# Last-tile rotations moved ahead of the last second layer, and two gate products moved from the fourth attention batch to the third, in an attention and mixture-of-experts block

**Trace summary.** The page is one execution under the profiler, slowest core; times in us unless marked ns, Lnnn a source line. Parts: engine busy times, 40 slices in busy tenths (PEclk is TensorE's granted clock), DMA queues, the critical chain, the costliest instruction groups (busy, mean ns, idle before and its releaser), DMA issues.

```text
span 403.0 us, 6897 instructions
## 1 busy us (share of the span) xinstructions
PE 299.3 (74%) x2343; PEld 237.2 (59%) x2343; DVE 282.4 (70%) x589; ACT 248.5 (62%) x394; POOL 240.2 (60%) x266
## 2 busy tenths in 40 slices
PE   1274589968676768776699996999999999995000
PEld 0152357857465656665566874678888888884000
DVE  3896952798479964686443568989898988973057
ACT  3288435776487675864653674799788888880000
POOL 7017685478765997988989770005455455466840
PEclk9996957898898886999899998999999999999555
DMA  7959439683500056100004126114455464311353
GB/s 168 173 145 235 112 104 160 130 108 98 145 0 7 2 161 180 38 29 31 28 34 136 42 60 158 53 52 132 123 138 165 119 151 131 85 41 46 87 156 104
DMA packets 46098, 40.99 MB, mean 102 GB/s; under 512 B 6000, under 2 KB 39265, under 8 KB 46064
## 3 DMA queue, kind: packets, MB, share of 16 engines
q1 hardware_dynamic: 35198, 30.51, 30.5%
q10 hardware_dynamic: 7922, 3.97, 6.1%
q0 software_dynamic: 2944, 6.08, 4.5%
HBM read 18.12 MB, written 12.14 MB: 75 GB/s over the span
## 4 chain that ended last, share of the span: by engine, by line
PE 38%; POOL 7%; DVE 7%; issue 4%; ACT 4%; DMA 3%; SPq 2%; DVEq 0%; POOLq 0%; ACTq 0%
POOL p L606 4%; PE ps L1053 3%; PE ps L1054 3%; PE ps L1055 3%; PE ps L1080 3%; PE ps L1036 3%; PE ps L1038 3%; PE ps L1037 3%; PE ps L1002 2%; DMA hidl<-expert_rows 2%; PE ps L865 1%; POOL slot_rows L587 1%; DVE back L1885 1%; SPq L303 1%; PE ps L806 1%
## 5 line engine op out<-in xcount | busy, mean ns | idle before, releaser
L644 POOL DMA_INDIRECT expert_rows<-yo,xt x60 | 58.5, 975 | 77.5 <-DVE yo L1846 66.8
L606 POOL TENSOR_TENSOR p<-pe,p 128x512 f16<-128x512 f32 x64 | 73.6, 1168 | 12.6 <-ACT pe L1306 6.7
L1591 DVE TENSOR_REDUCE nm<-ps 128x4 f32<-128x512 f32 x64 | 42.7, 687 | 28.8 <-PE ps L738 28.5
L1306 ACT ACTIVATE pe<-ps,small 128x512 f32<-128x512 f32 x64 | 44.0, 688 | 26.4 <-PE ps L764 26.1
L1306 ACT ACTIVATE p<-ps,small 128x512 f16<-128x512 f32 x64 | 44.0, 688 | 0.0
L1865 DVE TENSOR_TENSOR hidl<-ps,hidh 128x1024 fp32r<-128x1024 f32 x30 | 36.5, 1219 | 8.3 <-ACT hidh L1378 8.3
L735 PE MATMUL ps<-bs,identh 128*128 128x512 bf16 x64 | 28.6, 447 | 18.4 <-DVE nm L1591 10.4
L759 PE MATMUL ps<-idr,bt_r 128*128 128x256 f32 x128 | 36.8, 371 | 5.0 <-DMA q_even<-mvz 2.8
L1375 ACT ACTIVATE ps<-ps,bias 128x512 f32<-128x512 f32 x60 | 37.3, 661 | 0.7 <-PE ps L1038 0.5
L587 POOL DMA_INDIRECT slot_rows<-zst,rt_room x32 | 32.0, 999 | 8.7 <-issue 6.9
L1661 DVE TENSOR_REDUCE ot<-ps 64x72 f32<-64x216 f32 x64 | 24.2, 378 | 17.1 <-PE ps L782 16.6
(11 more groups left out here) (306 smaller groups left out, 832.3 us busy)
## 6 DMA issues: line engine op xcount, KB each, us to landing
wr<-in_w_cat SPq DMA_DIRECT2D x15, 512.0 KB, 3.7
slot_rows<-lin_t ACTq DMA_DIRECT2D x15, 258.0 KB, 6.4
xt<-slot_rows SPq DMA_DIRECT2D x15, 258.0 KB, 3.4
k<-ks SPq DMA_DIRECT2D x18, 128.0 KB, 2.4
q_even<-qz SPq DMA_DIRECT2D x6, 256.0 KB, 4.2
q_odd<-qz SPq DMA_DIRECT2D x6, 256.0 KB, 5.7
q_even<-qz SPq DMA_DIRECT2D x12, 128.0 KB, 2.4
q_odd<-qz SPq DMA_DIRECT2D x12, 128.0 KB, 3.1
```

The costliest lines, as they stand in the source:

```text
L606: nc.gpsimd.tensor_tensor(p2[:, n % 2, c], pe[:, n % 2, c], p1[:, n % 2, c], ALU.subtract).then_inc(s["p2_done"], 1)
L644: nc.gpsimd.indirect_dma_start(expert_rows, bass.IndirectOffsetOnAxis(ap=xt_i[:, t % XRING, i, P:P + 1], axis=0), yo[:, t % YRING, i, :], ...
L1306: A(buf[:, n % 2, g * 512:(g + 1) * 512].rearrange("p (i a c) -> p i a c", a=2, c=BQ), src, ACT.Exp, bias=small[:, 1:2]).then_inc(s[done], 1)
L1591: V.tensor_reduce(nm[:, h % 2, 4 * g:4 * g + 4, i4], ps[:, g, :].rearrange("p (i c) -> p i c", c=P), AX.X, ALU.max, negate=True).then_inc( ...
```

**Timings so far.**

| | before |
|---|---|
| median of 3 runs (lowest to highest) | 405.18 us (404.32 to 405.48) |
| the profiled execution's own time | 404.78 us |
| its span | 403.0 us |
| PE busy, share of the span | 299.3 us, 74% |
| DVE busy | 282.4 us, 70% |
| ACT busy | 248.5 us, 62% |
| POOL busy | 240.2 us, 60% |

**Task.**

```python
h = _layernorm(x, ln_g, ln_b)
lin_out = _linear_attention(...)                 # no window
win_out = _window_attention(..., rel_bias)       # 16 heads, window of 65
gate_in = jnp.concatenate([lin_out, win_out, h], axis=-1)
gate = jax.nn.sigmoid(jnp.maximum(gate_in @ wg1 + bg1, 0.0) @ wg2 + bg2)
out = gate * lin_out + (1.0 - gate) * win_out
return out @ wo + bo + x
...
tw, ti = jax.lax.top_k(logits, K)                # 2 of 8 experts per token
h = jax.nn.gelu(jnp.einsum('bsd,edf->besf', xn, w1) + b1[None, :, None, :], approximate=False)
eo = jnp.einsum('besf,efd->besd', h, w2) + b2[None, :, None, :]
moe = jnp.einsum('besd,bse->bsd', eo, wdense)
rot = expm(gens[0]); rot = rot @ expm(gens[1]); rot = rot @ expm(gens[2])
nonabel = moe @ rot
```

**Modification.** There are two parts. In the expert stage, at step u = NTILE, both halves of the rotation of tile 13 now come before the second layer of tile 14, on TensorE and on VectorE; before, the second layer came first. In the attention stage, the gate's first-layer products of batches 0 and 1 and their ReLU on ScalarE go from pairs 1 and 2 of batch 3 to pairs 3 and 7 of batch 2, in PSUM bank 7 in place of bank 0; those of batch 2 stay in pair 3 of batch 3. Bank 7 also takes the turned negated row maxima, which gives the new waits on `negmaxT_done` and `gh_done`.

```diff
--- before.py
+++ after.py
@@ -841,15 +841,10 @@
                 last.then_inc(s["rank_ps"], 1)
 
             def beside_last_batch(p):
-                if 1 <= p <= 3:
-                    if p == 1:
-                        te.wait_ge(s["oT_done"], NB - 2)
-                        te.wait_ge(s["lin_free"], LIN_STEPS * (NB - 1))
-                    else:
-                        te.wait_ge(s["gh_done"], p - 1)
-                    if p == 3:
-                        te.wait_ge(s["oT_done"], NB - 1)
-                    gate_hidden(p - 1, 0)
+                if p == 3:
+                    te.wait_ge(s["oT_done"], NB - 1)
+                    te.wait_ge(s["lin_free"], LIN_STEPS * (NB - 1))
+                    gate_hidden(2, 0)
 
             def expm_steps():
                 gen = wm[:, M_GEN * P:(M_GEN + NG) * P].rearrange("p (i c) -> p i c", c=P)
@@ -972,7 +967,13 @@
                             te.wait_ge(s["v32_done"], 5)
                         elif b + 2 < NB:
                             te.wait_ge(s["qk32_done"], 2 * (b + 2) + (1 if j == 0 else 2))
+                        if h + 1 >= NHALF - 2:
+                            te.wait_ge(s["gh_done"], h + 1 - (NHALF - 3))
                         negmax_rows(h + 1)
+                    if b == 2 and p in (3, 7):
+                        te.wait_ge(s["negmaxT_done"], 6 + p // 4)
+                        te.wait_ge(s["oT_done"], p // 4 + 1)
+                        gate_hidden(p // 4, 7)
                     if b == 0 and p == 7:
                         te.wait_ge(s["v32_done"], 6)
                         te.wait_ge(s["negmaxT_done"], 3)
@@ -1089,13 +1090,13 @@
                 if u == 0:
                     te.wait_ge(s["proj_added"], 1)
                     project(NB - 1, 6)
-                if u == NTILE:
-                    second_layer(u - 1)
                 if u >= 2:
                     rotated(u - 2, 0)
-                if 1 <= u < NTILE:
+                if u == NTILE:
+                    rotated(u - 2, 1)
+                if 1 <= u <= NTILE:
                     second_layer(u - 1)
-                if u >= 2:
+                if u >= 2 and u != NTILE:
                     rotated(u - 2, 1)
                 if u < 3 * NB:
                     if u >= 1:
@@ -1328,8 +1329,10 @@
                     if p == 2:
                         high_queries(b + 2)
                         high_keys(b + 2)
-                if b == NB - 1 and 1 <= p <= 3:
-                    gate_relu(p - 1, 0)
+                if b == 2 and p in (3, 7):
+                    gate_relu(p // 4, 7)
+                if b == NB - 1 and p == 3:
+                    gate_relu(2, 0)
                 if n == 4:
                     act.wait_ge(s["b1s"], 1)
                     A(r1[:, 4, :], r1[:, 3, :], ACT.Exp).then_inc(s["b1s"], 1)
@@ -1852,10 +1855,10 @@
                 if u == 0:
                     dve.wait_ge(s["residual_biased"], NB)
                     add_projection(3, 6)
-                if u == NTILE:
-                    y_biased(u - 1)
                 if u >= 2:
                     rows_turned(u - 2, 0)
+                if u == NTILE:
+                    rows_turned(u - 2, 1)
                 if u < NTILE:
                     for j in range(2):
                         dve.wait_ge(s["hidh_done"], 2 * u + j + 1)
```

**Outcome.** New time over old: 0.9925, so faster.

The changed kernel takes 401.65 us (median of 20 runs, 400.03 to 405.25) against 404.86 us (20 runs, 403.57 to 408.38): ratio 0.9925, 95% interval 0.990 to 0.995, so 2.0 to 4.0 us faster. The profiled execution of it has a span of 398.5 us, that of before 403.0 us.

A forecast was written before the change was run, and what follows sets the result against it. GpSimd's subtractions were taken to bound batch 2, with TensorE and VectorE's matrix exponential joining the chain in batch 3. 405.2 - 2.8 - 1.35 = 401.0 us, plus a little for second-batch delay: 401.2 us, between 399.8 and 403.6.

The forecast's parts named there:

- of 5.2 us taken out of the fourth batch 2.8 us would come back: Batch 3, attention: two gates' products, 5.2 us, leave; 2.8 us recovered, from GpSimd's exponential waits (2.45 us) and issue gaps.
- the small gaps beside them: Batch 3: GpSimd's issue gaps beside its waits for exponentials, some 0.4 us of the 2.8 us to be recovered.
- the third batch can take both groups for nothing: Batch 2, pairs 3 and 7: a gate delays the next scores by 2.6 us; nothing charged, as TensorE has room.
- a close fit in its fourth pair: Batch 2, pair 3: GpSimd reaches a pair some 3 us behind its scores, against a 2.6 us delay.
- turning tile 13 ahead of the last second layer gives 1.35 us: Expert stage's end: GpSimd's 1.65 us wait for tile 13 falls to the usual 0.3 us, giving 1.35 us.
- The way to the other side: Batch 2, pair 3: gate holds up exponentials, GpSimd loses about 2.5 us twice, only 1.35 us returns; about 408.5 us.

**Why the prediction was right, and where it missed.**

The kernel became 0.75% faster (ratio 0.9925, 0.990 to 0.995), about 3.0 us. The forecast was 401.2 us and 4.0 us of gain; measured were 401.65 us. The two times are nearer to each other than the two gains, since the forecast set out from 405.2 us and the kernel before took 404.86 us over twenty runs: that part is luck. Direction and cause held; one term came out three times too large in the changed kernel's trace.

**The main cause: two groups of gate products left the fourth batch, and GpSimd no longer waits there.** From GpSimd's first subtraction of the third batch to the end of its last of the fourth, the kernel took 78.07 us before and 75.38 us after. With the gate products alone moved, and the end of the kernel as before, it took 75.38 us as well and the kernel was 0.63% faster (0.41 to 0.85%); with only the order at the end changed it took 78.10 us. The waits of 0.44, 0.43 and 1.58 us that GpSimd had for exponentials near the end of the fourth batch, 2.45 us together, were all gone, and its last four subtractions ran in one piece of 4.49 us.

**The forecast said that of 5.2 us taken out of the fourth batch 2.8 us would come back, since GpSimd is nearly as loaded as TensorE: right.** 2.69 us came back, 2.45 of them the three waits and 0.24 the small gaps beside them, for which the forecast had 0.4. GpSimd's pair at 218.2 us started at the same time in both traces although TensorE was 3.6 us ahead at about that time; only behind it did the lead count, and 2.69 us of it were enough to leave GpSimd without a wait. The sum was rightly taken from the waits of the engine that TensorE feeds, not from the work taken away.

**The forecast said that the third batch can take both groups for nothing, with a close fit in its fourth pair: right.** The change put products of 2.6 us ahead of the next scores, but GpSimd's subtractions of the next pair start at 177.81 us before and after. The exponentials that they need end at 177.41 us in the changed kernel (the last one starts at 176.71 and takes 0.70), 0.4 us ahead.

**The forecast said that turning tile 13 ahead of the last second layer gives 1.35 us: this step failed; it gave 0.43 us in the changed kernel's trace,** taken from VectorE's addition of the bias for tile 13 to the last scatter. The wait for tile 13's rows did fall from 1.65 to 0.30 us. But the forecast priced the second layer at the 3.1 us of before. TensorE waits 1.35 and 0.61 us around the two rotations just ahead of it, and in this trace the granted clock then fell from 1.00 to 0.50 (2.4 to 1.2 GHz): the second layer took 4.6 us from its first product to VectorE's next step, its products started 0.43 us apart in place of 0.23, and GpSimd waited 1.22 us for tile 14. With only this order changed, the clock fell again and the stretch gave 0.42 us. In three traces in which the clock stayed at its upper level the same stretch gave 1.32 to 1.34 us, the number of the forecast: one with seven unread products put into TensorE's waits, two with nothing added there and one group of gate products put back into the fourth batch. So the mechanism and its price at the upper clock were right, and the clock was left out; how often it falls in the twenty runs is not known. The kernel with the seven products was 1.2% faster than before (0.95 to 1.46%), against 0.75% without; the intervals just touch, and the 0.91 us that the stretch gives more is half of the 1.8 us between the medians. The clock also stayed up in two of five traces without such products, so it is not shown that they are what holds it.

**The way to the other side,** a loss of about 2.5 us twice in the third batch because the products hold up the exponentials, did not occur: in the traces with both groups moved, GpSimd keeps its pace there. Its own numbers (405.2 and 5.0 less 1.35) give 408.9 us, not the 408.5 that the forecast had.

**What stays open.** The forecast did not say which of the two groups counts. With one of them put back into the second pair of the fourth batch the kernel was no faster than before (1.0004, 0.9978 to 1.003), and in the third pair 0.9973 (0.9933 to 1.0013). In both traces TensorE's clock was at its lower level for some us there (with the group in the second pair it took 4.7 us in place of 2.6), so that the worth of each place at a level clock was not measured. What the traces do show is how it counts: in all five with at least one group left in the fourth batch, the stretch of the two batches ended 21.71 or 21.72 us after TensorE came to the third group there, so each us that TensorE lost or won counted in full; in the three with both gone it was 22.59 us, and GpSimd's own work set the end. Worked out with the time at the lower clock taken off, an estimate, one group in the second pair gives 75.5 to 76.6 us for the stretch and in the third 76.9 to 77.5 us, against 75.38 us with none and 78.07 us with two. The clock also fell to its lower level from 203 to 207 us in the trace with the gate products alone moved, and there it cost nothing: TensorE came to its eight linear-attention products of the third pair 45.84 us after the start of the stretch, as in the changed kernel's trace, where the clock stayed up. Why the clock falls in one execution and not in another stays open.

Of the 4.5 us between the two profiled spans, 2.69 and 0.43 us are in these two places. 1.26 us lie in the final gather and output, a part that took 24.0 to 25.6 us over eight traces without regard to the order ahead of it; it is taken for the scatter of single executions.

**What to carry to other kernels.**

Price work moved off one engine by the waits of the engine that it feeds: here 5.2 us of products left the batch in which TensorE was on the chain of waits, and 2.69 us came back, about the 2.45 us that GpSimd had waited. Where a reordering makes TensorE wait several times just ahead of work on the path, price that work at both levels of the clock (here 3.1 and 4.6 us). Compare traces by a stretch between two fixed instructions: three kernels with the same two batches agree within 0.01 us over 75 us, while whole runs of one kernel differ by 5 us.

**What the runs showed of the hardware.**

TensorE's granted clock fell or stayed under the same waits. With waits of 1.35 and 0.61 us around the two rotations of the last tile but one, the second layer behind (twelve products of 512 columns) took 4.6 us in three traces, most of it at a granted clock of 0.50, and 3.0 to 3.1 us in two, at 1.00; what decides between them is not in these runs.

One VectorE instruction with both operands in SBUF (128 x 512), whose median is 0.69 us, took 3.20 us in the one trace where GpSimd's two subtractions, which also have both operands there and take 2.27 us together, started 0.38 us behind it; it ended 0.55 us after them. In three other traces the same instruction started 0.30 or 0.31 us ahead of the end of such a subtraction, took 0.85 or 0.86 us, and again ended 0.54 or 0.55 us after it. GpSimd's cast behind the subtractions took 0.67 or 0.68 us in these four cases, in place of 0.21. The Trainium skill, SBUF — State Buffer, section "SBUF: two separate sides", says that a VectorE instruction with two SBUF inputs and a GpSimd one that reads SBUF take their shared pair of ports in turn, that the one that starts first has it for its whole instruction, and that the other fully blocks. The traces agree that one blocks until the other is done: 0.54 or 0.55 us behind the subtractions in all four. Which is first is not borne out by the recorded starts: VectorE's record of 3.20 us begins 0.38 us ahead of the subtractions. GpSimd was in a send of rows at that moment (199.02 to 199.98 us); beside such a send alone the instruction took 0.69 us in the seven other traces.
